# Two-layer latent transformer on eight cores: the last context key subtracted from the others once, the weight look-up spread further, the block weights quantised between batches, and one program with staggered token tiles at the end

## Chip, cores and metric

The kernel runs on all 8 cores of one Trainium2 chip. Each core computes 8 of the 64 sequences and needs nothing from the others. The metric is the device time in microseconds (us) of the slowest core.

## What is computed

x holds 64 sequences of 32 tokens of 256 values, the context 64 sequences of 257 rows of 128 values, with a mask of 257 keys. Everything is f32. Six residual blocks follow one another; the three that the change touches most are the two cross-attentions and the last two blocks:

```python
x = x + cross0(layernorm(x), ctx, mask)      # 16 query heads of 128 over 8 key heads, 257 keys
x = x + attn0(layernorm(x))                  # 32 heads of 64, 4 key heads, causal, rotary
x = x + experts0(layernorm(x))               # 32 experts of 96, the top 4 weighted
x = x + cross1(layernorm(x), ctx)            # 16 heads of 128, queries and keys rms-normalised
x = x + block1(layernorm(x))                 # ternary weights, see below
x = x + lut_ffn1(layernorm(x))               # silu(x Wg) * (x Wu) Wd, W = lut[index], 688 wide

def bitlinear(x, w):                         # block1: qkv, output and down projection
    s = 127 / max(max|x|, 1e-5);  xq = clip(round(x * s), -128, 127) / s
    t = 1 / max(mean|w|, 1e-5);   wq = clip(round(w * t), -1, 1) / t
    return xq @ wq.T
# block1: attention inside groups of 4 tokens (16 heads of 16, rotary), then silu(gate) * value, 512 wide
```

## The kernel before

A core has 256 tokens, two tiles of 128 rows. `build` (L2549) lists the stages, and `run` (L78) writes each engine's program: all stages' code for that engine one behind the other. An engine works strictly in the order written; semaphores are the only thing between engines. PE is TensorE, DVE is VectorE, ACT is ScalarE, POOL is GpSimd, SP issues most DMAs.

**The stages on the time axis of the profile.** Products of the first cross-attention's weights with the queries (`prepare`, L368) run to 57 us, its eight batches (`xattn_batches`, L535) to 162, self-attention with the key norms of the second cross-attention beside it to 250, the experts to 350, the second layer's queries to 390, its cross-attention to 488, and block attention, block feed-forward and look-up feed-forward to the end.

**A cross-attention batch** is one sequence. Its 512 score rows (16 heads of 32 tokens) are four groups of 128. TensorE makes the scores of all 257 keys (L746, in the second layer L742), DVE the row maxima (`maxima`, L593; L582), ScalarE the exponentials (`exps`, L697) with their sums. DVE inverts these and scales the probabilities (`inverse`, L597). TensorE turns keys 0 to 255 with 8 transposes (L788), ScalarE copies them out, and TensorE multiplies with the context rows (`products`, L757, L759). The 257th key doesn't fit 128 rows: its 128x4 probabilities are cut into three bf16 parts, each written three times, by DVE (L618 to L629), turned by 4 transposes (L794), copied by DVE (`take_last`, L631) and multiplied in one 9-row product (L761) with the three parts of the last context row, which DVE made early in `prepare` (`bfloat_parts`). Batch b+1's scores and maxima are issued before batch b is turned. The output of four batches is multiplied with the folded weights Bw (`project`, L763).

**The look-up** (`LookUp`, L237) turns 4-bit indices into weights in 8 chunks of 536 columns: DVE takes the lowest bit (L297) and the three others (L304), ScalarE makes 5 of the 8 pairs of a chunk from the lowest bit (L316), GpSimd 3 (L322), and DVE chooses between them 7 times by a bit (L338). Chunks 0 to 4 stand in `prepare`, before the first maxima in DVE's order; the rest is put between the batches by `Meanwhile` (L808), DVE's steps evenly over 15 spots, ScalarE's pairs by the table `PAIRS_BY`. `Meanwhile` also cuts self-attention's weights into a leading and a remaining part (`rest_of`, L176, on GpSimd), and `KeyNorms` the key weights.

**The block weights** (`BlockWeights`, L1955): once the queries of layer 1 are made, GpSimd cuts the look-up weights in two large halves (L173, L178: 128x2144) and then quantises the three ternary matrices with three operations each (L2031, L2033, L2035).

**The last three stages** are a second program: `clear_layer` (L130) clears all semaphores and holds every engine at a barrier, then `in_step` (L1922) issues each piece of work for tile 0 and then for tile 1. `quantise` (L1934) is six DVE operations; a sum over 4 terms is one reduction with a stride (L2190). The exponential's and both silu stages' tables are loaded at L2206, L2359 and L2486.

## Time and profile before

| | us |
|---|---|
| median of three runs | 571.65 (569.29 to 578.61) |
| the profiled execution, slowest core | 572.26 |
| its span, first to last instruction (core 5) | 570.4 |
| spans of the eight cores | 557.8 to 570.4 |
| busy: PE, DVE, ACT, POOL | 440.3, 363.8, 251.6, 157.1 |
| mean granted TensorE clock | 0.874 on core 5, 0.881 and 0.885 as medians of the dies |

All rows below are of core 5. In a window, each engine's busy time stands with its number of instructions; PEclk is the granted share of TensorE's full clock. In a timeline row, the first number is the start, the second the time from the start of a group to its end, xN the instructions in it, and the brackets hold the idle time before it and the instruction that ended it. A row's engine names are as above; `ps` is PSUM.

### The profile page before, as it was taken

The numbers are of one execution on the slowest core, as the hardware profiler recorded it, in microseconds if no ns is written. First come the engines' busy times: TensorE is split into PE (matmuls) and PEld (weight loads), VectorE is DVE, ScalarE is ACT, GpSimd is POOL, SyncE is SP. The second block draws the span as 40 slices with busy tenths as digits, with TensorE's granted clock in tenths as the row PEclk, the third lists the DMA queues.
The fourth block names the chain that finished last, engine by engine and source line by source line (L and its number), as shares of the span: only waits on it lengthen the run. The fifth ranks groups of instructions, "written<-read, shape, count | busy, mean of one in ns | idle before, by whom it ended". The sixth has DMA issues, their size and how long they took to land. (4 is left out here: it accounts for less than half of the span.)

```text
span 570.4 us, 7327 instructions; the slowest of 8 cores (557.8 to 570.4 us)
## 1 busy us (share of the span) xinstructions
PE 440.3 (77%) x2537; PEld 307.4 (54%) x2537; DVE 363.8 (64%) x873; ACT 251.6 (44%) x518; POOL 157.1 (28%) x122
## 2 busy tenths in 40 slices
PE   0697797579799989788988899687089998363667
PEld 0675343235476666575787898563044565241456
DVE  0889879983344879677665654565976632477542
ACT  0568465444545646516445543334046852111221
POOL 0335210712504057500012120526990000111000
PEclk9999668959999999979979999997559999765769
DMA  8972100003000013200195432600000000000000
GB/s 227 336 246 74 75 1 1 0 20 130 0 1 0 1 36 134 85 1 2 35 342 176 167 148 83 210 1 1 0 1 1 1 0 2 0 0 0 0 2 18
DMA packets 6966, 36.47 MB, mean 64 GB/s; under 512 B 2242, under 2 KB 2914, under 8 KB 4114
## 3 DMA queue, kind: packets, MB, share of 16 engines
q1 hardware_dynamic: 6642, 35.74, 18.6%
q8 instruction: 20, 0.33, 0.2%
...
q14 instruction: 16, 0.13, 0.1%
...
## 5 line engine op out<-in xcount | busy, mean ns | idle before, releaser
L958 ACT ACTIVATE kn_squares<-ps 128x512 f32<-128x512 f32 (+1 forms) x68 | 40.5, 597 | 25.7 <-PE ps L207 20.7
L223 POOL TENSOR_TENSOR rstd_all<-veps_all,minus_half 128x1 f32<-128x1 f32 x12 | 7.0, 582 | 155.1 <-DVE veps_all L217 91.9
L966 DVE TENSOR_REDUCE kn_sums<-kn_squares 128x4 f32<-128x512 f32 (+1 forms) x68 | 42.6, 679 | 8.7 <-ACT kn_squares L958 8.5
L322 POOL TENSOR_SCALAR lu_pair<-lu_low_bit,lu_difference,lu_table 128x536 f32<-128x536 int32 x24 | 26.1, 1093 | 59.3 <-DVE lu_pair L338 59.3
L742 PE MATMUL ps<-ctxT,QO 128*128 128x257 f32 x64 | 27.5, 518 | 16.7 <-DVE l1x_mx L582 16.6
L178 POOL TENSOR_TENSOR ex_rest<-ex_loaded,ex_head 128x768 fp32r<-128x768 f32 x12 | 22.3, 1859 | 46.7 <-ACT ex_head L1450 46.2
L746 PE MATMUL ps<-ctxT,QO 128*128 128x257 f32 x64 | 29.0, 544 | 4.0 <-ACT l0x_prob L697 4.0
L205 PE MATMUL ps<-kn_wk_head,kn_ctx_head 128*128 128x512 f32 (+1 forms) x68 | 30.0, 441 | 2.0 <-ACT kn_squares L958 1.3
L697 ACT ACTIVATE l0x_prob<-ps,l0x_nb 128x257 f32<-128x257 f32 x32 | 14.9, 473 | 35.3 <-DVE l0x_nb L595 35.2
L640 DVE TENSOR_TENSOR x_sb<-ps,x_sb 128x256 f32<-128x256 f32 x6 | 2.5, 425 | 42.2 <-PE ps L767 42.2
L338 DVE COPY_PREDICATED lu_pair<-lu_bit,lu_pair 128x536 f32<-128x536 int32 x32 | 26.0, 813 | 3.3 <-ACT lu_pair L316 1.2
L207 PE MATMUL ps<-kn_wk_head,kn_ctx_rest 128*128 128x512 f32 (+1 forms) x68 | 26.8, 395 | 0.0
L206 PE MATMUL ps<-kn_wk_rest,kn_ctx_head 128*128 128x512 f32 (+1 forms) x68 | 26.8, 394 | 0.0
L316 ACT ACTIVATE lu_pair<-lu_low_bit,lu_table,lu_difference 128x536 f32<-128x536 int32 x32 | 26.0, 829 | 0.0
L1062 POOL TENSOR_TENSOR sa_rsin<-sa_qk,sin 128x256 f32<-128x256 f32 (+1 forms) x20 | 14.8, 782 | 34.4 <-ACT sa_qk L1189 34.4
L205 PE MATMUL ps<-ex_head,ex_xT_head 128*128 128x384 f32 x64 | 24.2, 377 | 0.0
L688 ACT ACTIVATE l1x_rkr<-ps 128x257 f32<-128x257 f32 x32 | 12.1, 384 | 25.0 <-DVE l1x_mx L582 16.9
L742 PEld LDWEIGHTS ps<-ctxT,QO 128*128 128x128 f32 x64 | 11.4, 224 | 21.7 <-DVE l1x_mx L582 17.6
L338 DVE COPY_PREDICATED lut_weights<-lu_bit,lu_pair 128x536 f32<-128x536 int32 x24 | 19.7, 822 | 4.7 <-ACT lu_pair L316 2.5
L178 DVE TENSOR_TENSOR ex_hT_rest<-ps,ex_hT_head 128x384 fp32r<-128x384 f32 x16 | 8.9, 558 | 21.3 <-ACT ex_hT_head L1615 21.3
L207 PE MATMUL ps<-ex_head,ex_xT_rest 128*128 128x384 f32 x64 | 22.5, 351 | 0.0
L206 PE MATMUL ps<-ex_rest,ex_xT_head 128*128 128x384 f32 x64 | 22.4, 351 | 0.0
...
## 6 DMA issues: line engine op xcount, KB each, us to landing
...
```

The costliest lines, as they stand in the source:

```text
L178: return eng.tensor_tensor(rest.bitcast(F32R), src, head, ALU.subtract)
L205: eng.matmul(out, r[0][0], r[1][0], start=start, stop=False)
L206: eng.matmul(out, r[0][0], r[1][1], start=False, stop=False)
L207: return eng.matmul(out, r[0][1], r[1][0], start=False, stop=stop)
L316: eng.activation(self.value(c, v), self.low[c % 2][:, :], ACT.Identity, bias=self.table[:, 2 * v:2 * v + 1], scale=self.diff[:, v:v + 1]). ...
L322: eng.tensor_scalar(self.value(c, v), self.low[c % 2][:, :], self.diff[:, v:v + 1], self.table[:, 2 * v:2 * v + 1], ALU.mult, ALU.add).the ...
L338: eng.copy_predicated(self.value(c, to), self.bits[bit][:, :], self.value(c, other)).then_inc(self.chosen, 1)
L697: eng.activation(prob[p][:, g, :], src, ACT.Exp, bias=nb[p][:, g:g + 1], scale=scale, accum_out=sums[p][:, g:g + 1]).then_inc(sm["exp"], 1)
L742: eng.matmul(ps[:, g % 2, 0:CS], q, ctxT, start=True, stop=True).then_inc(sm["scored"], 1)
L746: mm = eng.matmul(ps[:, g, 0:CS], q, ctxT, start=True, stop=not masked)
L958: eng.activation(self.squares[n % self.RING][0:m, :], self.pl.ps[0:m, self.BANKS[n % 2], :], ACT.Square).then_inc(s["squared"], 1)
L966: eng.tensor_reduce(self.sums[0:m, c, a * GQ:(a + 1) * GQ], self.squares[n % self.RING][0:m, :].rearrange("p (h d) -> p h d", h=GQ), AX.X, ...
```

## The change

Seven things change, in the order of time. Line numbers behind "after" are those of the changed file.

1. The last context row is subtracted from the other 256 once (`centre`: two GpSimd operations of 128x1024, behind chunk 4's pairs). Since the probabilities of a row sum to one, the output is then the product over 256 keys plus the last row, which ScalarE adds as a bias when it copies the output (`take_output`). The three-part path of the last key is gone on all engines, in both cross-attentions. SP stores the centred context for the second layer; the last rows come in by one more DMA, broadcast to all partitions.
2. The look-up has four chunks in `prepare` in place of five. 26 of the remaining 36 DVE steps stand between the batches by a table, one at a time, the last 10 between the key norms' sums in self-attention; 15 of 20 ScalarE pairs likewise, 5 in self-attention. The last two chunks work on indices narrowed to one byte. The next chunk's lowest bit comes right behind the three others.
3. `inverse` scales two groups right behind each reciprocal.
4. The nine weight-quantising operations move from GpSimd to DVE, one at spots 0 and 2 of batches 0 to 4 of the second cross-attention. GpSimd cuts the look-up weights in 16 pieces in place of 2, each behind two more exponentials.
5. `quantise` has four operations: the factor 127 and its inverse are folded, and the rounding constant comes off on ScalarE, as it copies the (now f32) transposes. Three products or weightings of 256 columns become one of 768; the strided sum becomes two additions.
6. There is one program: semaphores of the first stages are cleared by GpSimd behind its last piece, and used again (`SpentCleared`); ScalarE, DVE and TensorE wait for that before they touch the tail's first piece. No barrier is left.
7. Tile 0's norm, quantisation, transposes and projection of block attention are issued before and inside tile 1's last `project` (TensorE pauses it after 4 of 16 heads), and class `Tail` gives each engine an order in which tile 0 runs ahead of tile 1, each tile with four PSUM banks of its own. ScalarE loads one silu table.

```diff
--- before.py
+++ after.py
...
-    EARLY = 5
+    EARLY = 4
+
+    WHOLE = 6
...
+    def narrow_late(self, eng):
+
+        eng.wait_ge(self.idx_in[-1], 16)
+        eng.tensor_copy(self.narrow[:, :], self.idx[:, self.WHOLE * self.COLS:]).then_inc(self.narrowed, 1)
...
+            if c + 1 < self.CHUNKS:
+                steps.append(lambda eng, c=c: self.low_bit(eng, c + 1))
             for k in range(len(self.TREE)):
                 steps.append(lambda eng, c=c, k=k: self.choose(eng, c, k))
-                if k == 2 and c + 1 < self.CHUNKS:
-                    steps.append(lambda eng, c=c: self.low_bit(eng, c + 1))
...
+            if c == look_up.EARLY:
+                pl.centre(eng)
...
+    def centre(eng):
+        eng.wait_ge(sm["ctx_in"], 32)
+        for n in range(2):
+            b = slice(n * B // 2, (n + 1) * B // 2)
+            eng.tensor_tensor(ctxn[:, b, :, :], ctxn[:, b, :, :], lastb[:, b, None, :].to_broadcast([P, B // 2, 2, CD]),
+                              ALU.subtract).then_inc(pl.centred, 1)
...
-                if m == 0:
-                    norm(0)
...
-            eng.tensor_tensor(lr[0][:, :], prob[q][:, :, CS - 1], factor[q][:, :], ALU.mult).then_inc(sm["last"], 1)
-            for k, g in enumerate((1, 2, 3, None)):
-                if g:
-                    norm(g)
-                eng.wait_ge(sm["last"], n + k + 1)
-                j = k // 2
-                if k % 2 == 0:
-                    eng.tensor_copy(pl9[q][:, :, 3 * j:3 * j + 3], lr[j][:, :, None].to_broadcast([P, GQ, 3])).then_inc(sm["last"], 1)
-                else:
-                    eng.tensor_tensor(lr[j + 1][:, :], lr[j][:, :], pl9[q][:, :, 3 * j], ALU.subtract).then_inc(sm["last"], 1)
-            eng.wait_ge(sm["last"], n + 5)
-            eng.tensor_copy(pl9[q][:, :, 6:9], lr[2][:, :, None].to_broadcast([P, GQ, 3])).then_inc(sm["last"], 1)
-
+                norm(2 * m)
+                norm(2 * m + 1)
...
+            eng.activation(Y[b // tile_of][:, :, r:r + S], ps[:, O, :].rearrange("p (h s) -> p h s", s=S), ACT.Identity,
+                           bias=bias).then_inc(sm["out_read"], 1)
...
-            eng.matmul(ps[:, O, :], ctxn[:, b, 1, :], pT[:, 1, :], start=False, stop=False)
-            eng.wait_ge(sm["pT_vector"], b + 1)
-            eng.matmul(ps[:, O, :], ctxl[:, b, :], pTl[:, :], start=False, stop=True).then_inc(sm["attended"], 1)
-
...
+                if pause and h == 4:
+                    pause(eng)
...
+        if tail:
+            tail().tensor_turn_ahead(eng)
...
-    PAIRS_BY, SPOTS = (3, 5, 8, 9, 12, 13, 14, 15), 15
+    PAIRS_BY = (2, 4, 5, 5, 6, 7, 8, 9, 10, 10, 12, 14, 15)
+
+    STEPS_BY = (1, 2, 4, 5, 6, 7, 8, 10, 11, 12, 13, 14, 15, 16, 17, 18, 19, 20, 21, 22, 23, 24, 25, 26)
+    GPSIMD_PAIRS_BEFORE = 3
...
+            for n, step in enumerate(weights.steps_left()):
+                sums_upto(min(n, 8))
+                step(eng)
...
+            for n, (c, v) in enumerate(weights.scalar_pairs_left()):
+                squares_upto(n + 1)
+                weights.look_up.scalar_pair(eng, c, v)
...
+    eng.tensor_scalar(st[:, 0:1], st[:, 2:3], 1e-5, 1.0 / 127.0, ALU.max, ALU.mult).then_inc(sem, 1)
...
+    eng.tensor_scalar(rounded, src, st[:, 1:2], MAGIC, ALU.mult, ALU.add).then_inc(ready, 1)
...
+    return eng.activation(out, src, ACT.Identity, bias=pl.mmagic[:, 0:1])
...
+            eng.wait_ge(pl.exponentials, (n + 1) * B * GQ // self.PIECES)
...
+    def vector(self, eng, b, spot):
+        n = 2 * b + spot // 2
+        if spot == 1 or n >= 3 * len(self.sizes):
+            return
+        pl, done = self.pl, self.s["quantised"]
+        j, step = divmod(n, 3)
+        k, d = list(zip(self.sizes, (pl.wqkv, pl.wo, pl.wd)))[j]
+        w = self.loaded[k][:, :]
+        if n == 0:
+            eng.wait_ge(self.s["wq"], 7)
...
+            eng.tensor_tensor(terms[:, 0:2 * D], terms[:, 0:2 * D], terms[:, 2 * D:], ALU.add).then_inc(base, 1)
+            eng.wait_ge(base, m + 5)
+            eng.tensor_tensor(cx[p][:, :], terms[:, 0:D], terms[:, D:2 * D], ALU.add).then_inc(base, 1)
...
+class Tail:
...
+        self.spent_cleared.gpsimd(eng)
+        att, ffn, last = self.pieces("gpsimd", eng)
+        att["root"](0)
...
+    def vector_ahead(self, eng):
+        self.spent_cleared.wait(eng)
+        att = self.pieces("vector", eng)[0]
+        att["norm"](0, 0)
+        att["rms_quantise"](0, 0)
+        att["rotate"](0, 0)
+
+    def vector(self, eng):
+        att, ffn, last = self.pieces("vector", eng)
+        att["scores"](0, 0)
+        att["norm"](1, 1)
+        att["weights"](0, 0)
+        att["rms_quantise"](1, 1)
+        att["weigh"](0, 0)
+        att["context_quantise"](0, 0)
+        att["rotate"](1, 1)
+        att["residual"](0, 0)
...
+    def tensor_turn_ahead(self, eng):
+        self.spent_cleared.wait(eng)
+        self.pieces("tensor", eng)[0]["turn_h"](0, 0)
+
+    def tensor_project_ahead(self, eng):
+        self.pieces("tensor", eng)[0]["project"](0, 0)
+
+    def tensor(self, eng):
+        att, ffn, last = self.pieces("tensor", eng)
+        att["shift"](0, 0)
+        att["turn_h"](1, 1)
+        att["project"](1, 1)
+        att["turn_c"](0, 0)
+        att["output"](0, 0)
+        att["shift"](1, 1)
+        ffn["turn_h"](0, 0)
+        ffn["ups"](0, 0)
+        att["turn_c"](1, 1)
+        att["output"](1, 1)
+        ffn["turn_g"](0, 0)
...
+class SpentCleared:
...
+    def gpsimd(self, eng):
+        eng.wait_ge(self.attended, 1)
+        eng.wait_ge(self.loaded, 16 * 6)
+        eng.sem_clear(self.numbers).then_inc(self.cleared, 1)
...
-        pl.clear_layer()
-        pl.out = out.rearrange("(t p) d -> p t d", p=P)
-        run(pl, block_attention(pl), block_ffn(pl), lut_ffn(pl))
```

What it moves is best seen in the engines' orders, where rows hold the line, the operation, output<-inputs and the shape. DVE in one batch of the first cross-attention (`l0x_`), from the first reciprocal on; before:

```order
L607 RECIPROCAL l0x_rinv_120<-l0x_sum_118 128x2
L611 TENSOR_SCALAR l0x_rfl_122<-l0x_rinv_120,any_valid 128x2
L618 TENSOR_TENSOR l0x_last_rest_110<-l0x_prob_105,l0x_rfl_122 128x4
L602 TENSOR_SCALAR l0x_prob_105<-l0x_prob_105,l0x_rfl_122 128x256
L625 CAST l0x_last_109<-l0x_last_rest_110 128x4x3
L602 TENSOR_SCALAR l0x_prob_105<-l0x_prob_105,l0x_rfl_122 128x256
L627 TENSOR_TENSOR l0x_last_rest_111<-l0x_last_rest_110,l0x_last_109 128x4
L602 TENSOR_SCALAR l0x_prob_105<-l0x_prob_105,l0x_rfl_122 128x256
L625 CAST l0x_last_109<-l0x_last_rest_111 128x4x3
L627 TENSOR_TENSOR l0x_last_rest_112<-l0x_last_rest_111,l0x_last_109 128x4
L629 CAST l0x_last_109<-l0x_last_rest_112 128x4x3
L338 COPY_PREDICATED lut_weights<-lu_bit_83,lu_pair_86 128x536
```

and after, in a batch of the same stage:

```order
L364 COPY_PREDICATED lut_weights<-lu_bit_80,lu_pair_83 128x536
L651 RECIPROCAL l0x_rinv_117<-l0x_sum_115 128x2
L655 TENSOR_SCALAR l0x_rfl_119<-l0x_rinv_117,any_valid 128x2
L646 TENSOR_SCALAR l0x_prob_108<-l0x_prob_108,l0x_rfl_119 128x256 x2
L651 RECIPROCAL l0x_rinv_117<-l0x_sum_115 128x2
L655 TENSOR_SCALAR l0x_rfl_119<-l0x_rinv_117,any_valid 128x2
L646 TENSOR_SCALAR l0x_prob_108<-l0x_prob_108,l0x_rfl_119 128x256 x2
L364 COPY_PREDICATED lu_pair_85<-lu_bit_79,lu_pair_86 128x536
```

The seven small operations of the last key are gone, and the look-up's steps stand singly between the pieces of a batch. GpSimd from the second layer's query norms (`rq`) on: `lf_` are the parts of the look-up weights, `bl_..._f` the ternary matrices. Before:

```order
L1809 TENSOR_TENSOR rq<-l1q_qs,minus_half 128x8 x4
L173 CAST lf_head<-lut_weights 128x2144
L178 TENSOR_TENSOR lf_rest<-lut_weights,lf_head 128x2144
...
L2031 TENSOR_SCALAR bl_qkv_f<-bl_qkv_f,bl_wscale 128x1536
L2033 TENSOR_SCALAR bl_qkv_f<-bl_qkv_f 128x1536
L2035 TENSOR_SCALAR bl_wqkv<-bl_qkv_f 128x1536
...
L2035 TENSOR_SCALAR bl_wd<-bl_down_f 128x1024
L80 UNCONDITIONAL_BRANCH
L133 ISA x2
L86 UNCONDITIONAL_BRANCH
L223 TENSOR_TENSOR rstd_all<-veps_all,minus_half 128x1 x2
```

and after, where the pair of L169 and L174 stands 16 times:

```order
L1862 TENSOR_TENSOR rq<-l1q_qs,minus_half 128x8 x4
L169 CAST lf_head<-lut_weights 128x268
L174 TENSOR_TENSOR lf_rest<-lut_weights,lf_head 128x268
...
L2755 ISA
L219 TENSOR_TENSOR rstd_all<-veps_all,minus_half 128x1
L2189 TENSOR_TENSOR bl_rs_269<-bl_rs_269,minus_half 128x1
L2194 TENSOR_TENSOR bl_prod_278<-bl_R_272 128x256
```

The quantising operations left GpSimd, the barrier (L133) became one clearing (L2755), and the roots come tile by tile. TensorE from tile 1's `project` (`Bw`) on, where `bl_h...` is block attention's normed input, `bl_R` its rotated heads and `bl_c...` its context; before:

```order
L767 MATMUL ps<-Bw_203,l1x_y_276 128x256 x16
L80 UNCONDITIONAL_BRANCH
L101 UNCONDITIONAL_BRANCH
L2251 MATMUL ps<-identb,bl_hq_5500 128x128 x2
L2251 MATMUL ps<-identb,bl_hq_5501 128x128 x2
L2259 MATMUL ps<-bl_wqkv,bl_hqT_5502 128x512 x2
...
L2272 MATMUL ps<-bl_R_5508,bl_shift 128x256 x6
L2272 MATMUL ps<-bl_R_5509,bl_shift 128x256 x6
L2279 MATMUL ps<-identb,bl_cq_5530 128x128 x2
L2279 MATMUL ps<-identb,bl_cq_5531 128x128 x2
```

and after:

```order
L2330 MATMUL ps<-ident,bl_hr_282 128x128 x2
L804 MATMUL ps<-Bw_218,l1x_y_266 128x256 x4
L2337 MATMUL ps<-bl_wqkv,bl_hqT_284 128x512 x2
L2337 MATMUL ps<-bl_wqkv,bl_hqT_284 128x256 x2
L804 MATMUL ps<-Bw_218,l1x_y_266 128x256 x12
L2345 MATMUL ps<-bl_R_272,bl_shift 128x256 x6
L2330 MATMUL ps<-ident,bl_hr_283 128x128 x2
L2337 MATMUL ps<-bl_wqkv,bl_hqT_285 128x512 x2
L2337 MATMUL ps<-bl_wqkv,bl_hqT_285 128x256 x2
L2351 MATMUL ps<-ident,bl_cr_302 128x128 x2
L2357 MATMUL ps<-bl_wo,bl_cqT_304 128x256 x2
L2345 MATMUL ps<-bl_R_273,bl_shift 128x256 x6
```

Tile 0's transposes and projection now stand ahead of and inside tile 1's `project`, and tile 1 follows one piece behind tile 0.

## Rows read from the trace of the kernel before

**Rows 1.** Windows: stretch, its length, busy us of each engine, PEclk, DMA share, GB/s

```profile
core 5: us, PE busy (x) PEld busy (x) DVE busy (x) ACT busy (x) POOL busy (x), PEclk, DMA share, GB/s
57.00:162.00 105.00, 85.30 (x297) 45.11 (x296) 71.79 (x196) 49.75 (x115) 32.15 (x20) 0.80 0.08 31
...
390.00:431.00 41.00, 22.20 (x56) 10.37 (x56) 32.77 (x67) 13.81 (x40) 37.65 (x14) 0.54 0.00 1
431.00:488.00 57.00, 54.69 (x242) 32.73 (x240) 24.76 (x123) 30.57 (x82) 0.00 (x0) 1.00 0.00 1
488.00:571.00 83.00, 43.89 (x190) 32.32 (x188) 45.56 (x123) 16.65 (x35) 7.05 (x11) 0.71 0.01 3
```

**Rows 2.** Timeline of TensorE: start us, us, instruction [idle before <-releaser], first cross-attention

```profile
52.05 4.75 PE L529 MATMUL ps<-s_wo,s_wvT 128*128 128x256 f32 x16 [2.88 <-ACT Bw L448]
...
64.00 1.23 PE L746 MATMUL ps<-ctxT,QO 128*128 128x257 f32 x2 [4.03 <-ACT l0x_prob L697]
```

**Rows 3.** Costliest groups of the page: count, busy, mean ns, idle before

```profile
L338 DVE COPY_PREDICATED lu_pair<-lu_bit,lu_pair 128x536 f32<-128x536 int32 x32 | 26.0, 813 | 3.3 <-ACT lu_pair L316 1.2
```

**Rows 4.** Timeline of DVE, first cross-attention

```profile
62.45 0.68 DVE L593 TENSOR_REDUCE l0x_mx<-ps 128x2 f32<-128x514 f32 x1
...
134.00 0.16 DVE L607 RECIPROCAL l0x_rinv<-l0x_sum 128x2 f32<-128x2 f32 x1
...
136.60 0.18 DVE L629 CAST l0x_last<-l0x_last_rest 128x12 bf16<-128x12 f32 x1
...
137.48 0.41 DVE L634 COPY l0x_pTl<-ps 9x512 bf16<-9x512 bf16 x1
```

**Rows 5.** Timelines of DVE and GpSimd where their instructions overlap, first cross-attention

```profile
101.85 9.14 DVE L304 TENSOR_SCALAR lu_bit<-lu_index 128x536 int32<-128x536 int32 x3
...
103.62 4.58 POOL L178 TENSOR_TENSOR kn_wk_rest<-kn_wk_loaded,kn_wk_head 128x2048 fp32r<-128x2048 f32 x1
```

**Rows 6.** Timeline of DVE, start of self-attention

```profile
172.63 0.43 DVE L178 TENSOR_TENSOR sa_xT_rest<-ps,sa_xT_head 128x256 fp32r<-128x256 f32 x1 [2.89 <-ACT sa_xT_head L1180]
```

**Rows 7.** Timeline of DVE, start of the second cross-attention

```profile
391.74 0.43 DVE L582 CUSTOM_DVE_ANT_0 l1x_prob<-ps,l1x_rkr 128x257 f32<-128x257 f32 x1 [1.90 <-ACT l1x_rkr L688]
...
400.44 4.54 DVE L618 TENSOR_TENSOR l1x_last_rest<-l1x_prob,l1x_rinv 128x4 f32<-128x4 f32 x1
```

**Rows 8.** Timeline of GpSimd, the same stretch

```profile
400.26 4.69 POOL L178 TENSOR_TENSOR lf_rest<-lut_weights,lf_head 128x2144 fp32r<-128x2144 f32 x1
```

**Rows 9.** Timeline of TensorE, second cross-attention

```profile
416.40 1.22 PE L742 MATMUL ps<-ctxT,QO 128*128 128x257 f32 x2 [16.08 <-DVE l1x_mx L582]
...
430.32 0.38 PE L761 MATMUL ps<-l1x_pTl,l1x_ctxl 9*128 9x512 bf16 x1
...
437.08 0.39 PE L761 MATMUL ps<-l1x_pTl,l1x_ctxl 9*128 9x512 bf16 x1
437.39 1.09 PE L788 MATMUL ps<-ident,l1x_prob 128*128 128x128 f32 x8
438.42 0.39 PE L794 MATMUL ps<-identb,l1x_last 128*9 128x128 bf16 x4
```

**Rows 10.** Timelines of TensorE and GpSimd, last `project` and the barrier

```profile
481.10 7.17 PE L767 MATMUL ps<-Bw,l1x_y 128*128 128x256 f32 x32 [0.69 <-ACT l1x_y L706]
496.44 0.40 PE L2251 MATMUL ps<-identb,bl_hq 128*128 128x128 bf16 x2 [8.16 <-DVE bl_hq L1949]
...
491.46 1.11 POOL L223 TENSOR_TENSOR rstd_all<-veps_all,minus_half 128x1 f32<-128x1 f32 x2 [63.15 <-POOLq L135]
```

**Rows 11.** The chain of waits that ended last: start us, us, engine, tile, line

```profile
515.10 1.91 DVE bl_cx L2190
...
531.24 0.43 PE ps L206
...
538.07 0.50 DVE bf_gr L1947
...
567.87 0.42 DVE x_sb L2481
```

625 lines of the change are left out of this document (363 added, 262 removed).

## Prediction

> **What bounds the kernel now.** I read the windows by stage first, then the timelines of TensorE and DVE at the start of each stage the change touches, GpSimd's timeline under them, and the chain of waits for the end. In the windows [rows 1] TensorE is busy 85.3 of 105 us in the first cross-attention, at a granted clock of 0.80, with DVE busy 71.8 beside it: two engines share that bound. In the second one it is busy 54.7 of 57 us at full clock from 431 us on, so there TensorE bounds; but in the 41 us before, it is busy 22.2 at a clock of 0.54, while GpSimd is busy 37.7. From 488 us to the end no engine is busy much over half: a chain of short steps bounds, at a clock of 0.71. The reader should see three places with slack (57 to 162, 390 to 431, 488 to the end) and one without.
>
> The sum is made against the profiled execution's own 572.26 us (span 570.4 and 1.9 around it), 0.6 over the median 571.65.
>
> **1. First cross-attention, its start included: -22.** DVE reaches the first maxima at 62.45 us [rows 4], because chunk 4's three bits, lowest bit and seven chooses stand ahead; TensorE, finished with its scores, sits idle 4.03 us and runs on at half speed, 1.2 GHz (1.23 us for two score products) [rows 2]. After, that chunk stands behind the maxima. Seven chooses at 0.81 [rows 3] and four bit operations (an estimate: under half a choose each, 1.5 together) bring the maxima 7 us forward, to about 55.
> What DVE then has to do: maxima 2 x (0.68 + some 0.2) = 1.8 a batch; inverse 2.78 before (134.00 to 136.78) [rows 4], of which the seven small operations, partly under the scalings beside them, are about 0.75, so 2.0; 8 x 3.8 = 30.4. From chunk 4 to chunk 6, 19 chooses at 0.81, 15.4 [rows 3]; bit operations and the narrowing, an estimate of 5.6 at the chooses' cost per column; sums and statistics, 1.7. In all 53 from 53 us on: 106. On top comes the time in which GpSimd holds DVE. Three bit operations that should take under 3 x 0.81 = 2.4 took 9.14 us over GpSimd's splitting of 2048 columns, which took 4.58 beside a copy ahead of it [rows 5], so such a two-input operation holds DVE for about its own length. The stage keeps the 4.58 and gets 2 x 1024 columns of centring, 4.6 by the same rate, with three cuts of 1024 at 2.3 in it: 16. DVE's floor is 122 us. TensorE's: 85.3 at 0.80 is 68 of full speed, less 8 x (0.31 + 0.32) for the last key's product and transposes [rows 9], 63: 57 + 63 = 120. Two engines with floors so near each other wait for each other; before, DVE did not work for 33 of the 105 us, 4 a batch. I keep about half of that, 18: the stage ends at 140 instead of 162. Ends: 132 (a third of the waits) and 150 (all of them less the gain at the start). The last key's copy, 0.41 [rows 4], goes from DVE too (0.33 a batch at its pace); it is in the halved waits. The centring itself is on nobody's path if GpSimd gets to it before the first products, at about 62 us; its row load waits for the same event as before, and the extra broadcast DMA runs where the mean DMA share is 0.08 [rows 1].
>
> **2. Self-attention: +6.** The ten steps left (nine chooses and three bits: 9 x 0.81 + 1.5 to 3 = 8.8 to 10.3) go ahead of the step that waits at 172.63 with 2.89 of DVE idle before it [rows 6]: 5.9 to 7.4 later, TensorE's projections behind it. Byte masks are not in the trace: the same price per column is one end, half of it the other (gain 3.5). Five ScalarE pairs go beside. Taken +6, ends +2 and +9.
>
> **3. Start of the second cross-attention: -16.** Its first maximum is at 391.74 [rows 7], but TensorE stands still for 16.08 us before 416.40, waiting for DVE's maxima, and ends the first batch's product at 430.7 [rows 9]. DVE is held: a subtraction of 128x4 values, as short as a 0.16 us one (the reciprocal of two columns [rows 4]), took 4.54 under GpSimd's 4.69 us splitting [rows 8]. After, that operation is gone from DVE, and GpSimd's next ones are an eighth as long: 4.69 / 8 = 0.59, one per two exponentials. The first batch then takes what a later one does plus its fill: maxima, exponentials, inverse and turning of batch 0 about 10, and two periods of 6.75 (430.32 to 437.08 [rows 9]) with scores at TensorE's lower clock for part of it: 391 + 10 + 13 = 414 where 430.7 was. Ends -8 (TensorE stays at 1.2 GHz for two batches more, 2 x 4) and -20.
>
> Here a row speaks for and against the change at once: what held DVE in [rows 7] was a two-input operation on each side, and the change puts 16 of them, though short, beside nine more DVE operations. The Trainium skill (GPSIMD Engine Reference, § 8 Key points) says the same of the shared SBUF interfaces: contention arises with DVE instructions in a 2-port mode or with two SBUF inputs. By that rule every quantising step could meet a piece and wait up to 0.59, 5 us over the batches, and maxima that read PSUM would not.
>
> **4. The other batches: -3.** TensorE is the bound there [rows 1]: each of seven periods of 6.75 loses the 9-row product (437.08 to 437.39, 0.31) and the four transposes (0.39 less overlap, 0.32) [rows 9]: -4.4. DVE gets 3 operations each of 1536, 512 and 1024 columns. 512 f32 columns took 0.50 [rows 11]; tripled and doubled as upper ends, 1.5 + 0.5 + 1.0 by three is 9; with a start-up share of 0.2 in the 0.50, 6.9. DVE was busy 24.8 of 57 us [rows 1], so this is covered; if a step delays the maxima of the next batch it costs its own 1, five times at most. I add 1.4 for that and for the pieces.
>
> **5. The end: -13.** From the last `project`'s end (481.10 + 7.17) to the last addition's end, 568.29, are 80.0 us [rows 10, 11]. Three things go. The barrier holds GpSimd's root to 491.46, 3.2 behind `project`'s end [rows 10], of which the addition and the statistics take some 1.3. Tile 0's root, norm, quantisation, transposes, projection and rotation are done before `project` ends; before, the first transposes came at 496.44, after 8.16 idle [rows 10]. The price is the pause, four short bf16 products and the f32 transposes, 1.1. And each strided sum of 1.91 [rows 11] becomes two additions, which at the 0.42 of an addition of 256 columns [rows 11] come to 1.2 for 512 and 256. Walking both tiles through the new orders with the durations of the chain, from `project`'s end on: tile 0's shift 3 (it starts at once), its scores 4.4, tile 1's norm only now, quantised at 9, tile 0's weighting 13, tile 1's rotation 15 and scores 20, tile 0's wide products 23 to 28 (12 at 0.43, the lower clock [rows 11]), tile 1's 35 to 41, both tiles' gate and up products to 58, the two down products 60 and 65.5, the last addition 66. That and the pause is 67: -13. DVE's busy time, 45.56 in 83 us [rows 1], less 2.8 of removed work and tile 0's head of 8, leaves a floor of 35, so the order, not the engine, sets it; ends -8 and -18. If the head start fails, see the third rival.
>
> Sum: -22 + 6 - 16 - 3 - 13 = -48: 572.3 - 48 = 524.
>
> **The rivals.** *All waits melt (508).* With DVE's load spread singly, both cross-attentions run at TensorE's pace: 132, +4, -20, -4 and -15: -65, so 507 to 509. For it: TensorE's second stage shows 54.7 of 57 busy. Against: the first stage has no engine with such slack as DVE has there.
>
> *GpSimd's holds cost full price (543).* Centring and cuts hold DVE where TensorE waits for it: stage one ends at 150 (+10), self-attention costs 9 (+3), the second start gains 10 (+6). For it: the 9.14 and 4.54 us rows [rows 5, 7]. Against: the operations that held longest are gone or an eighth.
>
> *The head start doesn't do what it says (534).* DVE, ScalarE and TensorE wait for GpSimd's clearing before tile 0's first piece, and GpSimd's last piece waits for the last exponentials. If it is late by more than `project`'s 7.17 us, everything of tile 0's head stands behind it again: +10. Against: behind the last exponentials GpSimd has one piece of about 1 us, and the last batch's turning and products are still to come.
>
> *Hardly a change (565 to 577).* The waits return in full behind the removed work: stage one bound by its chain of exponentials, self-attention +9, the end -8 taken back by the pause.
>
> *Slower (610).* DVE's single steps leave a gap in every batch, and TensorE's clock, which was at 0.54 of full in the stretch in which TensorE was idle half the time [rows 1], stays at 1.2 GHz in both cross-attentions. A batch of 6.1 us then takes up to 12.2, the two projects of 7.17 [rows 10] 14.3 each: 8 x 12.2 + 28.7 = 126 us. From 57 that is 183 (+21), from 390 it is 516 (+28); with +6 and -13: 614, or 610 with part of it at full clock. [...] Against: at 0.80 the first stage was already mixed, and the change takes work from DVE there.
>
> **How the numbers follow.** The forecast has 0.55, all waits melting 0.13, full holds 0.20, the late clearing 0.07, hardly a change 0.03, slower 0.02. The range 506 to 546 takes in the first three, with the late clearing, and what the unknown prices (byte masks, waits kept) make of each. A change of under 2%, 11.4 us, is about what a measurement of this kernel can't tell from none. Faster by more: 0.95; same 0.03; slower 0.02.
>
> **What would show it.** Right: first maxima at 55 us and the stage's last `project` ended near 140 with a clock over 0.80; self-attention longer by 4 to 8; no TensorE idle of over 5 us in the second cross-attention, 6.1 us a batch; `project` (1) split in two by block attention's products, and about 67 us from its end to the last addition. Wrong: a DVE row of several us over a GpSimd L607 or L174 row with TensorE idle behind it; a first row of block attention on DVE that comes after `project`; GpSimd's clearing last of all; or a second stage at a clock well under 1.

## The result: 514.7 us, where 524 was forecast

The changed kernel takes 514.74 us in the median (512.79 to 522.56), the kernel before 570.88 beside it: the ratio is 0.902 (95% interval 0.900 to 0.905), faster by 56 us. The eight cores' spans are 498.3 to 511.0 us, at a mean granted clock of 0.912 to 0.924 (before 0.874 to 0.892). Some executions have the cores of one die (0 to 3, or 4 to 7) at a lower granted clock and take some per cent longer; where a run's profile is such a one, its stretches are read on die 0, the undisturbed one, and set against die 0 of the changed kernel.

The stages' lengths, each the median over the eight cores of one profiled execution, with what the prediction expected:

```
stretch                                                  before  after  difference  forecast
start to first maximum of the first cross-attention        60.5   51.3      -9.2       -7
to the start of the last product of its project            99.0   85.6     -13.4      -15
to self-attention's first transposed rest (DVE)            11.0   13.9      +2.9    } +6
to the experts' first product                             108.1  108.6      +0.5    }
to the first maximum of the second cross-attention        108.0  108.8      +0.8
to the start of the last product of its project            94.0   70.7     -23.3      -19
to the last addition                                       79.1   64.2     -14.9      -13
```

The windows of the slowest core, 7, cut at the same places, the second cross-attention in two (columns as in [rows 1], the granted clock third from the end):

```profile
52.00:138.00 86.00, 71.06 (x248) 40.38 (x247) 68.60 (x133) 47.63 (x111) 36.15 (x21) 0.86 0.08 30
...
372.00:390.00 18.00, 13.95 (x41) 7.35 (x41) 14.56 (x47) 11.10 (x36) 5.74 (x10) 0.78 0.01 2
390.00:445.00 55.00, 52.63 (x218) 33.25 (x217) 30.99 (x110) 33.00 (x87) 14.78 (x26) 0.98 0.00 1
445.00:511.00 66.00, 41.13 (x182) 31.22 (x180) 35.62 (x93) 13.00 (x30) 5.18 (x9) 0.79 0.01 4
```

Against [rows 1], TensorE's clock rose from 0.80 to 0.86 in the first stage and from 0.54 to 0.78 at the second's start. DVE is now busy 69 of 86 us in the first stage, where it was 72 of 105.

DVE's timeline, at the start of both cross-attentions and over a GpSimd operation in the first:

```profile
51.66 0.68 DVE L637 TENSOR_REDUCE l0x_mx<-ps 128x2 f32<-128x514 f32 x1
...
77.49 1.67 DVE L655 TENSOR_SCALAR l0x_rfl<-l0x_rinv,any_valid 128x2 f32<-128x2 f32 x1
79.19 4.93 DVE L646 TENSOR_SCALAR l0x_prob<-l0x_prob,l0x_rfl 128x256 f32<-128x256 f32 x2
...
372.18 0.43 DVE L626 CUSTOM_DVE_ANT_0 l1x_prob<-ps,l1x_rkr 128x257 f32<-128x257 f32 x1 [1.90 <-ACT l1x_rkr L715]
...
375.40 1.29 DVE L646 TENSOR_SCALAR l1x_prob<-l1x_prob,l1x_rinv 128x256 f32<-128x256 f32 x2
...
384.27 0.95 DVE L2098 TENSOR_SCALAR bl_qkv_f<-bl_qkv_f 128x1536 f32<-128x1536 f32 x1
```

GpSimd's, at the same places:

```profile
77.19 1.94 POOL L169 CAST kn_wk_head<-kn_wk_loaded 128x2048 fp32r<-128x2048 f32 x1
79.22 4.50 POOL L174 TENSOR_TENSOR kn_wk_rest<-kn_wk_loaded,kn_wk_head 128x2048 fp32r<-128x2048 f32 x1
...
375.78 0.75 POOL L174 TENSOR_TENSOR lf_rest<-lut_weights,lf_head 128x268 fp32r<-128x268 f32 x1
```

And TensorE's, behind the first of these:

```profile
83.92 0.70 PE L824 MATMUL ps<-ident,l0x_prob 128*128 128x128 f32 x4 [3.29 <-DVE l0x_prob L646]
```

The first maxima come at 51.66 (62.45 in [rows 4]). Two scalings that take 0.62 elsewhere took 4.93 over GpSimd's 4.50: the hold of [rows 5] is still there, and on operations with one input in SBUF. The 128x2 operation just before (0.23 undisturbed) took 1.67, to the end of GpSimd's copy, which has one input itself. TensorE waited 3.29 us for the scalings. At 375 us, over a short piece, two scalings take 1.29 where one 128x4 subtraction took 4.54 in [rows 7]. Quantising 1536 columns takes 0.95, not the 1.5 of my upper end.

TensorE's timeline in the second cross-attention and into the end:

```profile
389.82 1.92 PE L793 MATMUL ps<-l1x_pT,l1x_ctx 128*128 128x512 f32 x2
...
436.13 0.38 PE L2330 MATMUL ps<-ident,bl_hr 128*128 128x128 f32 x2
437.17 1.97 PE L804 MATMUL ps<-Bw,l1x_y 128*128 128x256 f32 x8 [0.65 <-ACT l1x_y L737]
438.97 0.81 PE L2337 MATMUL ps<-bl_wqkv,bl_hqT 128*128 128x512 bf16 x4
439.62 5.35 PE L804 MATMUL ps<-Bw,l1x_y 128*128 128x256 f32 x24
444.80 2.75 PE L2345 MATMUL ps<-bl_R,bl_shift 128*128 128x256 f32 x12
```

From the first maximum to the end of batch 0's products were 391.74 to 430.70, 39.0 us, in [rows 7, 9]; now it is 372.18 to 391.74, 19.6 (medians over the cores: 37.1 and 18.6). The next four batches on core 7 end 5.9 to 6.4 us apart, where 6.75 was. Tile 0's transposes stand ahead of `project`, its four projections inside it (0.8 us), and its shifts follow without a gap, where [rows 10] had 8.16 us idle.

### The profile page after: what moved, and what is told of

It reads as the page before. It is cut to its first block, busy times and chain, and to the rows that moved or that the text cites. A ratio compares the mean times of both kernels' runs of the same rounds, so it can differ in the third digit from the quotient of the medians.

```text
span 511.0 us, 6989 instructions; the slowest of 8 cores (498.3 to 511.0 us)
## 1 busy us (share of the span) xinstructions
PE 417.1 (82%) x2457; PEld 302.9 (59%) x2457; DVE 340.0 (67%) x749; ACT 249.5 (49%) x516; POOL 145.8 (29%) x145
## 4 chain that ended last, share of the span: by engine, by line
PE 48%; DVE 30%; ACT 8%; issue 7%; DMA 6%; POOL 0%; DVEq 0%; SPq 0%; ACTq 0%; POOLq 0%
PE ps L201 6%; PE ps L804 5%; PE ps L203 5%; PE ps L202 5%; DMA ex_loaded<-L_experts 4%; DVE lu_pair L364 4%; PE ps L776 4%; DVE lut_weights L364 3%; DVE l0x_prob L646 3%; PE ps L1941 3%; DVE kn_sums L1009 2%; PE ps L793 2%; PE ps L1339 2%; DMA lu_index<-L_idx 2%; PE ps L791 2%
## 5 line engine op out<-in xcount | busy, mean ns | idle before, releaser
L174 POOL TENSOR_TENSOR ex_rest<-ex_loaded,ex_head 128x768 fp32r<-128x768 f32 x12 | 22.3, 1860 | 49.5 <-ACT ex_head L1501 49.0
L348 POOL TENSOR_SCALAR lu_pair<-lu_low_bit,lu_difference,lu_table 128x536 f32<-128x536 int32 x18 | 21.1, 1178 | 32.8 <-DVE lu_pair L364 32.8
L780 PE MATMUL ps<-ctxT,QO 128*128 128x257 f32 x64 | 25.8, 489 | 3.4 <-ACT l0x_prob L724 3.4
L724 ACT ACTIVATE l0x_prob<-ps,l0x_nb 128x257 f32<-128x257 f32 x32 | 14.9, 471 | 26.1 <-DVE l0x_nb L639 26.1
L776 PE MATMUL ps<-ctxT,QO 128*128 128x257 f32 x64 | 24.2, 461 | 3.4 <-DVE l1x_mx L626 3.4
L1106 POOL TENSOR_TENSOR sa_rsin<-sa_qk,sin 128x256 f32<-128x256 f32 (+1 forms) x20 | 14.9, 779 | 35.2 <-ACT sa_qk L1237 35.2
L174 DVE TENSOR_TENSOR ex_hT_rest<-ps,ex_hT_head 128x384 fp32r<-128x384 f32 x16 | 8.9, 558 | 22.7 <-ACT ex_hT_head L1666 22.7
L201 PEld LDWEIGHTS ps<-kn_wk_head,kn_ctx_head 128*128 128x128 f32 (+1 forms) x68 | 12.3, 181 | 19.5 <-issue 9.7
L364 DVE COPY_PREDICATED lu_pair<-lu_bit,lu_pair 128x536 f32<-128x536 int32 x24 | 20.1, 839 | 5.6 <-ACT lu_pair L342 3.7
L342 ACT ACTIVATE lu_pair<-lu_low_bit,lu_table,lu_difference 128x536 f32<-128x536 int32 x24 | 19.5, 827 | 2.6 <-DVE lut_weights L364 2.6
L724 ACT ACTIVATE l1x_prob<-l1x_prob,l1x_nb,rq 128x257 f32<-128x257 f32 x32 | 18.8, 591 | 1.0 <-DVE l1x_nb L629 1.0
L626 DVE CUSTOM_DVE_ANT_0 l1x_prob<-ps,l1x_rkr 128x257 f32<-128x257 f32 x32 | 13.2, 422 | 9.1 <-PE ps L776 4.6
L174 POOL TENSOR_TENSOR sa_wqkv_rest<-sa_wqkv_loaded,sa_wqkv_head 128x1024 fp32r<-128x1024 f32 x5 | 12.0, 2399 | 25.1 <-ACT sa_wqkv_head L884 25.1
## 6 DMA issues: line engine op xcount, KB each, us to landing
lw_wo<-L_Wo SPq DMA_DIRECT2D x1, 2048.0 KB, 19.6
```

Source lines behind the costliest of these rows:

```text
L174: return eng.tensor_tensor(rest.bitcast(F32R), src, head, ALU.subtract)
L201: eng.matmul(out, r[0][0], r[1][0], start=start, stop=False)
L348: eng.tensor_scalar(self.value(c, v), self.low_of(c), self.diff[:, v:v + 1], self.table[:, 2 * v:2 * v + 1], ALU.mult, ALU.add).then_inc(s ...
L364: eng.copy_predicated(self.value(c, to), self.bit_of(c, bit), self.value(c, other)).then_inc(self.chosen, 1)
L724: eng.activation(prob[p][:, g, :], src, ACT.Exp, bias=nb[p][:, g:g + 1], scale=scale, accum_out=sums[p][:, g:g + 1]).then_inc(sm["exp"], 1)
L776: eng.matmul(ps[:, g % 2, 0:CS], q, ctxT, start=True, stop=True).then_inc(sm["scored"], 1)
```

## The experiments

All are the changed kernel with one thing undone or moved. Times are medians of the kernel against 514.74; "stage one" is the stretch of 85.6, "stage two" that of 70.7, "the tail" that of 64.2, read as medians over the cores of the run's profile. The tail varies by 2.5 us between runs that don't touch it (64.2 to 66.7), and from core to core within a run, with stage two shorter where the tail is longer: in the changed kernel, core 0 has 68 and 66.8, core 7 has 72 and 63.8. So for the tail the two are also read together, from the second cross-attention's first maximum to the last addition: 135.8. Self-attention, from its first transposed rest to the experts' first product, varies by up to 3.5 (107.5 to 111.0) in runs that don't touch it. Only more than that is read as an effect.

**Chunk 4 of the look-up ahead of the maxima again.** The tables that spread the steps and pairs are moved to match; the centring stays.

```diff
-    EARLY = 4
+    EARLY = 5
...
```

> The changed kernel with only the look-up's chunk 4 put back ahead of the first maxima (the centring stays where it is, the same ten steps are left for self-attention). My theory, that DVE's whole load sets the first cross-attention's end: the first maxima come 7 to 9 us later (near 60 instead of 51.3), but the end of the stage's last project, 137.5 in the median of the cores, moves only 1 to 4 us, since DVE has the same work to do; whole kernel 516 to 519. Rival, that the 9 us at the start are gained one for one because TensorE's chain sets the stage: end of the stage at 145 to 147, whole kernel 522 to 524.

Measured: 519.9. On die 0, the first maxima come at 62.4 instead of 51.2, stage one is 79.8 long instead of 84.7: its end is 6.3 later (4.4 by the median of all eight cores). That lies between the two theories, DVE's load (1 to 4) and one for one (7.5 to 9.5), and settles for neither: of the 11 us won at the start some 5 are given back in the batches. Forecast of the whole: 516 to 519, missed by 1.

**All look-up steps between the batches.** `STEPS_BY` spreads 36 steps over the 24 spots, `PAIRS_BY` all 20 pairs, and GpSimd's pairs of chunks 6 and 7 stand before the third and the fifth cut.

> The changed kernel with all 36 look-up steps, all ScalarE pairs and GpSimd's pairs of the last two chunks between the batches of the first cross-attention, none left for self-attention. If DVE's load bounds the stage, its last project ends 8 to 12 us later than 137.5, and self-attention gives back 4 to 7: whole kernel 517 to 522. Rival, that the batches had room (DVE was busy 68.6 of 86 us): the stage ends 0 to 3 later, self-attention gives back 4 to 7, whole kernel 510 to 513.

Measured: 520.4, in the range of the first theory. Stage one grows by 9.0 (94.6), the next stretch shrinks from 13.9 to 11.0, the experts begin 5.5 later. DVE's load does bound stage one here: ten steps (9 chooses and 3 bit operations, some 8.5 us of DVE) cost their whole price there.

**TensorE's share of the last key.** Four transposes and one 9-row product in every batch, with a constant.

```diff
-            eng.matmul(ps[:, O, :], ctxn[:, b, 1, :], pT[:, 1, :], start=False, stop=True).then_inc(sm["attended"], 1)
+            eng.matmul(ps[:, O, :], ctxn[:, b, 1, :], pT[:, 1, :], start=False, stop=False)
+            eng.matmul(ps[:, O, :], pl.identb[0:9, 20:21].to_broadcast([9, P]), pl.identb[0:9, None, :].to_broadcast([9, 4, P]), start=False, stop=True).then_inc(sm["attended"], 1)
...
```

> The changed kernel with TensorE's share of the last key put back in both cross-attentions: four bf16 transposes and one 9-row product in every batch, of data that add nothing (a zero factor), and the wait for the addition before them in two batches. By my terms 0.63 us a batch where TensorE bounds: the second cross-attention 70.1 us becomes 74 to 75.5; in the first, which I hold bound by DVE, 0 to 3. Whole kernel 519 to 522. Rival, that TensorE's pace doesn't bound either stage any more: under 2 us in both together, 515 to 516.

Measured: 521.9, stage two 74.6 (+3.9), stage one 85.9 (+0.3). The places and sizes are as forecast (0.63 us a batch makes 4.4 to 5.0); the remaining 2 to 3 us of the whole lie in self-attention (111.0), which the edit doesn't touch. That is the longest of the runs that don't touch it; why stays open.

**The last key's whole path back**, on TensorE and DVE, with the removed code (`inverse`, `take_last`, the waits) and a product with zero weights.

> The changed kernel with the last key's path put back on TensorE and on DVE: the seven small operations between the scalings, the copy of the turned parts, and their waits; the context stays centred, the product's weights are zero. Over the run with TensorE's share alone, my terms give DVE 1.1 us a batch in the first cross-attention, if DVE bounds it: 7 to 9 us there, and 0 to 2 in the second, 70.1 becoming 74 to 77. Whole kernel 526 to 531. Rival, that these small operations were in the shadow of others (the look-up's spreading and the pieces are what counts): within 2 us of the run with TensorE's share alone. A second rival: the two-input operation on DVE meets GpSimd's pieces in the second stage and costs 3 us or more there.

Measured: 542.9. Stage one grows by 17.1 at its end (103.0 long), stage two by 9.6. Both are beyond my ranges (7 to 9 more than TensorE's share, and a stage two of at most 77), and so is the whole (526 to 531): the path costs 28 us, as much as half of the change's gain. TensorE's groups in stage one of this run (core 2), and the same view of the kernel before (core 5), idle time last:

```profile
L821 PE MATMUL ps<-l0x_pTl,identb 9*128 9x512 bf16 x8 | 4.0, 494 | 14.3 <-DVE l0x_pTl L681 14.3
```

```profile
L761 PE MATMUL ps<-l0x_pTl,l0x_ctxl 9*128 9x512 bf16 x8 | 3.3, 417 | 11.6 <-DVE l0x_pTl L634 11.6
```

DVE, and then TensorE, around one such copy in the kernel before:

```profile
89.09 0.69 DVE L593 TENSOR_REDUCE l0x_mx<-ps 128x2 f32<-128x514 f32 x1
...
89.89 0.76 DVE L338 COPY_PREDICATED lut_weights<-lu_bit,lu_pair 128x536 f32<-128x536 int32 x1
90.75 0.76 DVE L338 COPY_PREDICATED lu_pair<-lu_bit,lu_pair 128x536 f32<-128x536 int32 x1
91.39 0.40 DVE L634 COPY l0x_pTl<-ps 9x512 bf16<-9x512 bf16 x1
```

```profile
91.85 0.42 PE L761 MATMUL ps<-l0x_pTl,l0x_ctxl 9*128 9x512 bf16 x1 [2.87 <-DVE l0x_pTl L634]
```

The reader should see that TensorE's 9-row product waits 11.6 us in eight batches of the kernel before for DVE's copy of the turned parts. In DVE's order the copy stands behind the first half of the next batch's maxima and behind look-up steps. The row with the 11.6 was there to be read, and I had not read it.

**The same instructions, but nobody waits.** The transposes, the product and the copy read constants, and the waits between the engines are gone.

```diff
-            eng.tensor_copy(pTl[:, :], ps[0:9, TL, 0:256].bitcast(BF16)).then_inc(sm["pT_vector"], 1)
+            eng.tensor_copy(pTl[:, :].rearrange("p (a b) -> p a b", a=4), pl.identb[0:9, None, :].to_broadcast([9, 4, P])).then_inc(sm["pT_vector"], 1)
...
-            eng.wait_ge(sm["pT_vector"], b + 1)
```

> The run with the last key's path on both engines cost 28 us over the changed kernel (17.1 in the first cross-attention, 9.6 in the second), where TensorE's share alone cost 7 (0 and 3.9). This run keeps every instruction of it on both engines, but nobody waits: TensorE's transposes and 9-row product read a constant, DVE's copy of 9x512 reads a constant, and the waits between the two engines for it are gone. My theory now: about half of DVE's part is not its work but the wait that I left out, TensorE's 9-row product for DVE's copy, which stands behind the next batch's maxima and look-up steps in DVE's order. Then the first stage grows by 8 to 11 instead of 17, the second by 4 to 6 instead of 9.6; whole kernel 527 to 534. Rival, that it is DVE's work with GpSimd's holds on it: the first stage by 15 to 18, whole kernel 539 to 543. Second rival, waits only: the first stage by 0 to 3, whole kernel 520 to 524.

Measured: 533.2, stage one +8.2 (93.8), stage two +8.6 (79.3). The theory of half work, half wait holds in stage one; in stage two the work is 8.6 against an expectation of 4 to 6, and the wait 1.0. So the path, put back, costs by the stages' lengths: in stage one 0 for TensorE's work, 8 for DVE's, 9 for waiting; in stage two 3.9, 4.7 and 1.0. The 9 stand for all the waits that this run leaves out. That for the copy is the only one of them at which TensorE's rows show idle time, but it was not put back by itself.

**Two large pieces on GpSimd, sixteen without pacing, and the quantisation there.**

```diff
-    PIECES = 16
+    PIECES = 2
...
-            eng.wait_ge(pl.exponentials, (n + 1) * B * GQ // self.PIECES)
```

> The changed kernel with GpSimd's cut of the look-up weights in two pieces of 2144 columns right after the queries, as before, and everything else as changed. My theory, that a long two-input operation on GpSimd holds whatever DVE has to do from SBUF (its scalings too, not the removed 128x4 subtraction alone): the first product of batch 0 in the second cross-attention, 19.6 us after its first maximum now, comes 6 to 10 us later (two pieces of 4.7 less the sixteen short ones), with TensorE's clock down behind it; the stage 70.1 becomes 76 to 82, whole kernel 521 to 527. Rival, that the hold needed the removed two-input operation on DVE: under 2 us, 514 to 517.

Measured: 520.7, just under the range; stage two on die 0, 76.5 against 70.5: +6.0, at the lower end. Batch 0's products end 24.6 us after the first maximum, 6.3 later than on die 0 of the changed kernel (18.3). DVE, GpSimd and TensorE on core 3:

```profile
370.57 3.91 DVE L629 SCALAR_TENSOR_TENSOR l1x_nb<-l1x_mx,rq 128x2 f32<-128x2 f32 x1
...
374.59 6.71 DVE L646 TENSOR_SCALAR l1x_prob<-l1x_prob,l1x_rinv 128x256 f32<-128x256 f32 x2
```

```profile
369.76 4.70 POOL L174 TENSOR_TENSOR lf_rest<-lut_weights,lf_head 128x2144 fp32r<-128x2144 f32 x1
374.41 1.97 POOL L169 CAST lf_head<-lut_weights 128x2144 fp32r<-128x2144 f32 x1
376.45 4.69 POOL L174 TENSOR_TENSOR lf_rest<-lut_weights,lf_head 128x2144 fp32r<-128x2144 f32 x1
```

```profile
382.42 1.23 PE L776 MATMUL ps<-ctxT,QO 128*128 128x257 f32 x2 [5.91 <-DVE l1x_mx L626]
```

Two scalings (0.62 undisturbed) last 6.71, through the copy and the subtraction. The removed 128x4 operation was not needed for the hold.

For the second, the wait before each of the sixteen pieces goes and the pieces stay short.

> The changed kernel with the sixteen pieces one behind the other, not waiting for exponentials. If what counts is that the pieces are short, DVE gets in between them and the stage grows by at most 2: 514 to 517. If what counts is their pacing, that is, GpSimd's total of 16 x 0.75 two-input time falling at the start where TensorE waits for DVE: the stage grows by 4 to 8, whole kernel 519 to 523, most of the way to the two large pieces.

Measured: 514.6, stage two 70.3. Taking the pacing away costs nothing measurable: the pieces' shortness counts.

For the third, GpSimd does the nine quantising operations ahead of the sixteen pieces, and DVE waits for them before tile 0's norm.

> The changed kernel with the nine weight-quantising operations on GpSimd, ahead of the sixteen pieces; DVE waits for them before tile 0's head. Before, they took 23 us there. By my terms DVE's 6.9 us of these operations were covered, except about 1.4: if one-input operations on GpSimd don't hold DVE, the stage shortens by 0 to 2 and the pieces, which then start 22 us later, catch up by the last batches: 513 to 516. Rival, that one-input operations on GpSimd hold DVE too, so that the move to DVE was what freed the start: the first product of batch 0 comes 5 us or more later, the stage grows by 5 to 12, 520 to 527.

Measured: 517.3, between the two ranges; stage two 74.8 (+4.1), with batch 0's products ending 22.7 us after the first maximum instead of 18.6: less than the rival's 5 to 12, and against my theory, by which it would have shrunk. On core 3:

```profile
372.48 5.41 POOL L2098 TENSOR_SCALAR bl_qkv_f<-bl_qkv_f 128x1536 f32<-128x1536 f32 x1
377.98 4.09 POOL L2100 TENSOR_SCALAR bl_wqkv<-bl_qkv_f 128x1536 bf16<-128x1536 f32 x1
```

```profile
376.70 5.51 DVE L646 TENSOR_SCALAR l1x_prob<-l1x_prob,l1x_rinv 128x256 f32<-128x256 f32 x2
```

The two scalings last to the end of GpSimd's second operation (382.07). So a one-input operation on GpSimd holds DVE as well, and that these operations left GpSimd was part of the gain.

**No head start.** `vector_ahead`, `scalar_ahead`, `tensor_turn_ahead` and `tensor_project_ahead` are called at the head of the tail's own programs.

> The changed kernel without tile 0's head start: its norm, quantisation, transposes, projection and rotation stand behind the second cross-attention's last project on all engines, the rest of the staggered tail as changed. My term: 11.8 us of chain (norm to rotation) less 1.1 for the pause, and tile 1's chain then follows tile 0's closer: the stretch from the last project's end to the last addition, 65.3, becomes 72 to 77; whole kernel 521 to 526. Rival, that tile 1's chain sets the tail anyway and hides tile 0's: 65 to 68, 514 to 517.

Measured: 527.9, beyond 521 to 526; the tail 78.2 (+14.0), a little above the range of 72 to 77. Some 2 of this are only moved, as the pause and what it holds are no longer inside stage two: from the second first maximum to the last addition are 147.1, +11.3. TensorE on core 2, from `project` on:

```profile
434.38 7.14 PE L800 MATMUL ps<-Bw,l1x_y 128*128 128x256 f32 x32 [0.87 <-ACT l1x_y L735]
446.26 0.41 PE L2324 MATMUL ps<-ident,bl_hr 128*128 128x128 f32 x2 [4.73 <-DVE bl_hr L1982]
...
451.60 5.49 PE L2339 MATMUL ps<-bl_R,bl_shift 128*128 128x256 f32 x12 [2.90 <-DVE bl_R L2226]
```

The shifts begin 10.1 us after `project`'s end, and last 5.49 us at a granted clock of 0.51, instead of 2.75 at 1.00 in the changed kernel: after a stretch in which TensorE was mostly idle they run at the lower clock too.

**In step, with and without the head start.** The calls in class `Tail` stand piece by piece for tile 0 and then tile 1 on all engines.

```diff
         att["scores"](0, 0)
+        att["scores"](1, 1)
+        att["weights"](0, 0)
...
```

> The changed kernel, tile 0's head start kept, with the rest of the tail in step: each piece for tile 0, then for tile 1, on all four engines, as before. Without the head start the stretch from the last project to the last addition grew by 14.0, nearly the whole gain of 14.9, so staggering by itself should be worth little. If the head start is what counts: 64.2 becomes 64 to 68, whole kernel 514 to 518. Rival, that the head start pays only because the tiles are staggered behind it (in step, tile 0 waits for tile 1's head anyway): 72 to 78, whole kernel 522 to 528.

Measured: 518.3, the tail 66.2 (+2.0, within its variation), both stretches together 136.8 (+1.0). The head start works without staggering.

> The changed kernel without the head start and in step: of the tail's changes only the missing barrier, the shorter quantisation, the wide products and the two additions remain, against 79.1 before. By my terms the barrier is 1.9 to 3, two strided sums 1.6, two operations less in each of six quantisations 1 to 2: 79.1 becomes 73 to 75, and staggering without a head start (78.2) would even cost. Whole kernel 523 to 526. Rival, that ScalarE's conversions and the f32 transposes take these gains back: 77 to 80, whole kernel 526 to 530.

Measured: 530.6 (528.6 in the execution whose stretches are read), beyond 523 to 526; the tail 75.4, a little above 73 to 75, and both stretches together 145.7. The staggered order without a head start has 78.2 and 147.1 there, but a shorter whole (527.9), so that staggering alone costs anything is not shown. Of the tail's 14.9 us, 3.7 are the barrier, the quantisation, the sums and the rest, which no run took apart; the head start is worth 9 in step (9.2 by the tail, 8.9 by both stretches) and 11 to 14 staggered.

**Fewer steps between the batches**, the version that the second run pointed to.

```diff
-    STEPS_BY = (1, 2, 4, 5, 6, 7, 8, 10, 11, 12, 13, 14, 15, 16, 17, 18, 19, 20, 21, 22, 23, 24, 25, 26)
+    STEPS_BY = (1, 2, 4, 5, 6, 7, 8, 10, 11, 12, 13, 14, 15, 16, 17, 18, 19, 19, 19, 19, 19, 19, 19, 19)
...
```

Of the 17 steps left, ten stand ahead of self-attention's first transposed rest and seven behind it.

> A version that the runs point to: ten look-up steps more between the batches cost 8.5 us there and gave back 4 in self-attention, so seven fewer (chunk 6's bits, lowest bit of chunk 7 and five chooses) should give more than they cost. 19 steps between the batches, 10 ahead of self-attention's first transposed rest, and chunk 7's last 7 behind it, where DVE is idle 7.8 us; ScalarE's five pairs follow two squares each. If DVE bounds the first stage to its end: its last project ends 3 to 6 earlier than 137.5, self-attention 0 to 3 longer, whole kernel 509 to 513. Rival, that the last batches are bound by TensorE already, as the removed steps stand in the last seven spots: 0 to 1 earlier, self-attention 0 to 3 longer, whole kernel 514 to 518.

Measured: 516.7 (512.6 at the lowest), no difference from the changed kernel that can be told, and not the 509 to 513 expected. Stage one ends 3.7 earlier, as DVE's load would have it, but the first transposed rest comes 1.6 later after that and self-attention takes 2.6 more (111.2). Whether the latter is its variation or the chooses behind the rest, this run doesn't settle.

## Why the prediction was right, and where it was not

The direction and the places of the gain are right, and most of its size: 48 us were forecast, 56 came. The measured 514.7 lies nearer to the rival *all waits melt* (508) than to the forecast (524), and the sum's terms came out like this.

**Part 1, first cross-attention: -22, measured -22.1** (159.6 to 137.5 at its last product). The start came 9.2 earlier, not 7. For the batches I had DVE busy 53 + 16 = 69 us and idle 18; it is busy 68.6 and idle 17.4. But the 69 is right by luck. Adding up on core 7 by how much DVE's operations exceed the usual duration of their kind (those by over 0.2 us) gives an estimate of 22 us of holds by GpSimd, not 16, so DVE's own work was some 47, not 53: both terms missed by 6, and the misses cancelled. By the same estimate GpSimd's five cuts of 1024 columns cost 8.5 (I had three, 6.9), the copy and the subtraction of 2048 columns 5.8 (I had 4.58), a cut that I left out (`kn_ctx_rest`) 3.8, the pairs 1.6, and the centring 2.2 (I had 4.6). That copies hold too was there to be read at [rows 5]. This is what GpSimd did under the three bit operations there (101.85 to 110.99):

```profile
101.16 2.37 POOL L173 CAST kn_wk_head<-kn_wk_loaded 128x2048 fp32r<-128x2048 f32 x1
103.62 4.58 POOL L178 TENSOR_TENSOR kn_wk_rest<-kn_wk_loaded,kn_wk_head 128x2048 fp32r<-128x2048 f32 x1
108.16 2.53 POOL L178 TENSOR_TENSOR sa_wqkv_rest<-sa_wqkv_loaded,sa_wqkv_head 128x1024 fp32r<-128x1024 f32 x1
```

The 9.14 us lay under all three, the one-input copy included, and not under the 4.58 alone. Two more things were not priced: that TensorE waited for the copy of the last parts (11.6 us in the kernel before, a row that I had left unread), and that the path's waits would cost as much as its work. DVE's small operations were worth 8 us, where 8 x 1.1 makes 8.8, and the waits 9 more. Had I read that row, the waits would have been a term and not a share. Undone one at a time, the last key (17.1 to 17.4), chunk 4's place (4 to 6) and the ten steps left for self-attention (9.0) add up to over 30, where 22.1 was gained; they were not undone together, and the order inside `inverse` was not undone by itself.

**Part 2, self-attention: +6, measured +3.4** (2.9 at the first transposed rest, 0.5 behind it). The rest came 2.9 late, not the 5.9 to 7.4 worked out. The term that was mis-sized is the price of the ten steps. DVE at the start of self-attention, core 7:

```profile
139.70 0.76 DVE L364 COPY_PREDICATED lu_pair<-lu_late_bit,lu_pair 128x536 f32<-128x536 uint8 x1
140.36 0.67 DVE L1009 TENSOR_REDUCE kn_sums<-kn_squares 128x4 f32<-128x512 f32 x1
...
142.19 1.13 DVE L330 TENSOR_SCALAR lu_late_bit<-lu_narrow 128x536 uint8<-128x536 uint8 x3
143.24 0.67 DVE L1009 TENSOR_REDUCE kn_sums<-kn_squares 128x4 f32<-128x512 f32 x1
```

A choose lasts 0.76 but the next operation starts 0.65 after it, and the three bit operations take 1.05 so: 9 x 0.65 + 1.05 = 6.9, where I had 8.8 to 10.3 from a mean duration of 0.81, which held operations had raised a little. The steps also filled the 0.27 and 0.28 us that DVE waited for squares before [rows 6], beside its 2.89, and the eight sums went by some 0.7 faster: 6.9 - 3.4 - 0.7 = 2.8. Byte masks cost the same 0.76 as words, so neither end of that price mattered.

**Parts 3 and 4, second cross-attention: -19, measured -23.3.** This is the largest miss. The start's -16 became -18.5 by the medians (37.1 to 18.6; 39.0 to 19.6 on the slowest cores); the hold's mechanism is shown by two runs (+6.0 with large pieces, +4.1 with quantisation on GpSimd). I had priced only two-input operations as holds and put the quantisation's move to DVE down as a cost, where it was a gain. And I had given the last key only TensorE's share, 4.4, which the run confirms with 3.9; its small operations on DVE and their waits cost another 5.7 in this stage, most of it before batch 0's end (21.6 after the first maximum with the whole path, 16.7 with TensorE's share alone). The later batches' -3 became -4.8: the 1.4 that I had added for delayed maxima and pieces did not come. The three things undone one at a time, 9.6, 6.0 and 4.1, make 19.7 of the 23.3; they were not undone together. The added work of DVE was forecast with 6.9 (the terms as given, 1.1 + 0.5 + 0.8 by three, make 7.2) and took 6.3 by its nine rows (2.9, 1.3 and 2.1 for the three matrices). That it was hidden is not shown by a run of its own; the four periods read on core 7 average 6.1, as 6.75 less the last key's share would have it.

The Trainium skill (GPSIMD Engine Reference, § 8 Key points) says that DVE instructions in a 2-port mode or with two SBUF inputs contend with GpSimd. The traces agree for the 128x2 product with two SBUF inputs (3.91 us, 0.16 undisturbed) and for the maxima that read PSUM, which were not held (0.43). The scalings have one SBUF input and were held (5.51 and 6.71 for 0.62), which fits that rule only if they ran in a 2-port mode; no row shows the mode. The 5 us that I worked out from it for the sixteen pieces did not show in those four periods.

**Part 5, the end: -13, measured -14.9.** The order of terms was right: the head start is the largest (8.9 to 14.0 by the two runs), barrier, quantisation and sums are small (3.7 together). What the walk didn't say is that staggering is worth at most 2 by itself, within the variation.

**The rivals.** *All waits melt* came nearest, from below: its terms were 132, +4, -24 and -15, and 137.5, +3.4, -23.3 and -14.9 came. Only in stage one did the waits not melt. *Holds at full price* did not occur as a whole, but its sign did: the 4.93 us row over GpSimd's L174 with TensorE idle 3.29 us behind it is what I had written down as a sign of being wrong. The sum had kept 4.58 for that very hold, so the time does not contradict it. *Late clearing* did not occur: GpSimd's last piece ended at 427.4 on core 7, ten us before `project`. *Slower* did not either: the clock rose in both stages.
